# An eight-core graph-attention block with LoRA feed-forward: batch-norm statistics, matmuls without a use and another order of vector work

## The chip, the cores and the metric

The kernel runs on all eight cores of one Trainium2 chip, two of the sixteen batches on each; the cores do not exchange data. The metric is the device time of one execution in microseconds, that of the slowest core.

## The reference

Input x is 16 batches x 1024 nodes x 12 steps x 16 features. `xn` is x normalized over the 1024 nodes; U1, U2, U3, W1, W2, W3, be, bs, Ve, Vs, cheb (3 x 1024 x 1024) and Theta are inputs.

```python
xn = (x - mean(x, axis=1)) / sqrt(var(x, axis=1) + 1e-6)          # per batch, step and feature, over 1024 nodes
xp = transpose(xn, (0, 1, 3, 2))
lhs_t = einsum('bnft,n->btf', xp, U1) @ U2
rhs_t = einsum('f,bnft->bnt', U3, xp)
E = softmax(einsum('tu,buv->btv', Ve, sigmoid(lhs_t @ rhs_t + be)), axis=1)      # 12 x 12
x_tat = einsum('bnft,btu->bnfu', xp, E)
lhs_s = einsum('bnft,t->bnf', x_tat, W1) @ W2                     # 1024 x 12
rhs_s = einsum('f,bnft->btn', W3, x_tat)                          # 12 x 1024
S = softmax(einsum('nm,bmv->bnv', Vs, sigmoid(lhs_s @ rhs_s + bs)), axis=1)      # 1024 x 1024
rhs_c = einsum('kij,bij,bift->kbjft', cheb, S, x_tat)
x = x + transpose(relu(einsum('kbjft,kfo->bjot', rhs_c, Theta)))
t = tokens(x)                                                     # then a 1024-wide feed-forward with ten
t = t + ffn(layernorm(t))                                         # rank-4 adapters, of which the top 2 count
```

## The kernel before, in words

**Storage of numbers.** The large matmuls are made of float16 pairs: a factor is scaled by a power of two and split in a high half (`v_high`, `y_high`, `high`, ... on ScalarE) and a low half (what the high one leaves out: `v_low`, `y_low`, `low`, ... on VectorE, or on GpSimd), and three products of halves replace one. So each factor needs a power of two from its largest absolute value. That is taken per partition by VectorE (`v_max` in 16 pieces for Vs, `ch_max` for the three slices of the Chebyshev weights of a block); one matmul with a matrix of 1/1024 (`ones`) adds the partitions' maxima, and `power` makes a power of two of the sum.

**Head.** x lies in SBUF with nodes on partitions. TensorE transposes it (`transposes(g)`, line 1410; a group g is one batch and one half of the 192 step-feature pairs, 96 partitions x 1024) into two PSUM banks for each group. ScalarE copies each group to `xr` (`x_copy`, L1130) with its sum as a by-product, and for three groups squares it, centred, with a sum (`square`, L1137); VectorE does the fourth (L650, L651). TensorE makes the products of x with U (`u_products`, L1402, whose matrix has a column of ones that gives a sum too) and the sums of U (L1430). Then VectorE has the chain to `rs`, `nmean_pe` and `nmr` (L655 to L666): scale and shift of the normalization. With `nmr` ScalarE normalizes and splits x (`x_norm`, `x_high`), GpSimd makes the low halves (`xtl`, L438), and the chain of the small attention E goes to and fro between VectorE, TensorE and ScalarE (L672 to L708), with `v_max` (L591) in the gaps. From E come `klf` (L711, L713), its halves, the Theta factors `y_factor` (L340: groups 0 and 1 on VectorE, 2 and 3 on GpSimd), the low-rank matrices of the big attention (24 matmuls at L1472, `lr_high`, `lr_low` L723), the Y tiles (x times Theta factors, 16 of them, L1492, `y_high`, `y_low` L729) and the scaled halves of Vs (`v_low`, L597).

**Blocks.** S is worked through in eight column blocks q of 128, each with two units n (one for each batch). The logits of a pair of batches in a block are made with seven products of half size (M1 to M7, L1540, 12 matmuls each); a product's factors come from `add_bs` (L739) on the low-rank products `prod` (L1507), ScalarE's `tanh` and `scale`, GpSimd's combinations (L462 to L470) and the halves of each factor. VectorE adds the parts of the logits and takes their maxima (`first_sum` L797, `second_sum` L802, `max_11` L806, `logits_12` L811, `logits_22` L817, `logits_21` L823), ScalarE has the exponentials (L1268), TensorE transposes them (`exp_transposes`, L1567), VectorE multiplies by each Chebyshev slice (`mask`, L784), both halves are made (`high` on ScalarE, `low` L788 on VectorE), and TensorE does the three convolutions of a unit (`convolve`, L1578, 24 matmuls each). Block 0 has plain products (L1558). The Chebyshev slices of a block are three DMAs (`load_ch`, L363) into the place of the block before, each issued on SP's queue when `mask(n - 1, k)` is done; in the blocks 1 to 4 two pieces of the feed-forward weights (`load_piece`, L370), and in most a load of `bs`, stand behind them on the queue; a piece is issued when an earlier one's maximum is done.

**What sets the order.** Every engine's program is written out by hand, with semaphores: an engine works its list strictly in order. For VectorE the order within a block is the loop that begins with `mask(n - 1, 0)`; for TensorE it is the loop with `product(q, M1)`. The Chebyshev sum `ch_sum` (L1587) waits for the fourth `add_bs` too, since it uses the bank `p_a` of the low-rank products. `ch_scale` (L852 to L856) gives `mask` and `row_scale` (L834, L838) their factor.

After the last block come a sum for the layer norm, the gates and the feed-forward.

## Time and profile before

| quantity | value |
|---|---|
| time, median of 3 runs | 428.33 us (428.13 to 428.5) |
| the profiled execution, its own time | 430.97 us |
| its span on the slowest core (core 2) | 428.7 us |
| spans of cores 0 to 7 | 423.6, 424.7, 428.7, 428.2, 428.5, 427.4, 421.7, 424.3 us |
| busy on core 2: TensorE, VectorE, GpSimd, ScalarE | 376.3, 355.7, 218.4, 216.0 us |
| share of engines in the chain of waits that ended last | TensorE 53%, VectorE 29%, issue 9% |

The profiler watches one execution; the time of that execution is 2.3 us longer than the span of its slowest core. A busy TensorE is one with a matmul in its pipeline, at whatever clock. The granted clock is a share of the full 2.4 GHz. In a row, "x4" are instructions counted together, the number before the engine is their time from start to end (of one, if there is one), and a bracket at the end is idle time of the engine ahead of the row with what ended it. A float32 matmul counts as two instructions. DMA rows give the time of the issue, and below it the time from issue to landing.

### The profile page before, as it was taken

Reading aid. Unit: us, or ns where it says so; the run is one execution under the profiler, and the core shown is the slowest. Engines: PE = TensorE matmul, PEld = TensorE weight load, DVE = VectorE, ACT = ScalarE, POOL = GpSimd, SP = SyncE. Lnnn points to the kernel's source line nnn. Section 1 sums busy time; section 2 is a strip of 40 time slices with the busy share of each in tenths; the row PEclk is TensorE's granted clock in tenths of the full one; section 3 lists DMA queues with packets and bytes.
Section 4 is the critical chain, followed back from the end, with each engine's and each line's share of the span. In section 5 each row is a group of like instructions: output and inputs, shape, how many; then the busy total and the mean of one; then the engine's idle time right before and its main releaser. Section 6 shows DMA issues by size and latency. Waiting matters only on the chain.

```text
span 428.5 us, 7668 instructions; the slowest of 8 cores (421.7 to 428.7 us)
## 1 busy us (share of the span) xinstructions
PE 376.5 (88%) x2967; PEld 275.6 (64%) x2967; DVE 355.7 (83%) x578; ACT 216.0 (50%) x289; POOL 218.4 (51%) x167
## 2 busy tenths in 40 slices
PE   3933988699799999999999999999999797689897
PEld 3932555355665764864874874775675386579896
DVE  1689989977868998998998898898899998889722
ACT  2655795367534653662753563663644776540200
POOL 2036024477930860860680581389689779941400
PEclk9755799989599999999999999999999999859988
DMA  8930010305031143134116106105023840000202
GB/s 228 324 112 0 16 53 2 98 0 147 2 102 47 51 130 117 50 98 150 50 58 189 50 13 171 51 2 147 8 94 117 242 150 0 2 0 2 76 2 73
DMA packets 10922, 34.53 MB, mean 81 GB/s; under 512 B 1070, under 2 KB 3758, under 8 KB 10374
## 3 DMA queue, kind: packets, MB, share of 16 engines
q1 hardware_dynamic: 10886, 34.05, 26.2%
q8 instruction: 23, 0.38, 0.4%
q14 instruction: 13, 0.11, 0.1%
HBM read 32.28 MB, written 1.57 MB: 79 GB/s over the span
## 4 chain that ended last, share of the span: by engine, by line
PE 55%; DVE 29%; issue 9%; POOL 3%; ACT 2%; DMA 1%; DVEq 0%; SPq 0%; ACTq 0%
PE bank L1540 23%; PE bank L1578 11%; DVE main_arena L788 6%; PE bank L1713 5%; DVE main_arena L784 3%; PE bank L1492 3%; PE bank L1567 3%; DVE ch_scale L856 2%; PE bank L1472 2%; PE bank L1402 2%; PE bank L1410 2%; PE bank L1507 1%; DMA x<-in_x 1%; POOL vt_arena L448 1%; PE bank L1558 1%
## 5 line engine op out<-in xcount | busy, mean ns | idle before, releaser
L1540 PE MATMUL bank<-vt_arena,main_arena 128*128 128x512 f16 x588 | 132.3, 379 | 2.2 <-DVE row_arena L802 2.2
L456 POOL TENSOR_TENSOR main_arena<-main_arena 128x512 f16<-128x512 f32 x53 | 65.2, 1249 | 116.3 <-ACT main_arena L1227 98.3
L1578 PE MATMUL bank<-yx_arena,main_arena 128*128 128x192 f16 x1152 | 107.5, 254 | 11.1 <-DVE main_arena L788 8.6
L1578 PEld LDWEIGHTS bank<-yx_arena,main_arena 128*128 128x128 f16 x1152 | 99.6, 102 | 17.6 <-DVE main_arena L788 12.5
L1540 PEld LDWEIGHTS bank<-vt_arena,main_arena 128*128 128x128 f16 x588 | 56.6, 98 | 64.4 <-issue 2.7
L1261 ACT ACTIVATE main_arena<-main_arena 128x1024 f16<-128x1024 f32 x48 | 50.6, 1055 | 54.8 <-DVE main_arena L784 53.7
L788 DVE TENSOR_TENSOR main_arena<-main_arena 128x1024 f16<-128x1024 f32 x48 | 68.9, 1439 | 0.0
L784 DVE SCALAR_TENSOR_TENSOR main_arena<-ch_arena,ch_scale,bank 128x1024 f32<-128x1024 f32 x46 | 57.5, 1278 | 10.1 <-PE bank L1567 7.9
L1713 PE MATMUL bank<-vt_arena 128*128 128x192 f16 x384 | 38.5, 270 | 1.9 <-DVE vt_arena L335 1.9
L1713 PEld LDWEIGHTS bank<-vt_arena 128*128 128x128 f16 x384 | 37.0, 108 | 2.4 <-issue 2.2
L1211 ACT ACTIVATE main_arena<-main_arena 128x1024 f32<-128x1024 f32 x15 | 15.8, 1050 | 34.6 <-DVE main_arena L739 34.6
L1227 ACT ACTIVATE main_arena<-main_arena 128x512 f16<-128x512 f32 x51 | 29.4, 617 | 4.6 <-POOL main_arena L467 3.3
L1492 PE MATMUL bank<-yx_arena,ch_arena 96*128 96x288 f16 x192 | 25.5, 287 | 6.8 <-DVE yx_arena L729 5.3
L843 DVE TENSOR_REDUCE ch_max<-ch_arena 128x1 f32<-128x1024 f32 x23 | 27.8, 1208 | 0.0
L1492 PEld LDWEIGHTS bank<-yx_arena,ch_arena 96*128 96x128 f16 x192 | 18.2, 98 | 13.0 <-DVE yx_arena L729 6.5
L448 POOL TENSOR_TENSOR vt_arena<-main_arena,vt_arena 128x1024 f16<-128x1024 f32 x8 | 19.4, 2444 | 13.6 <-ACT vt_arena L1157 13.6
L739 DVE SCALAR_TENSOR_TENSOR main_arena<-bank,fac,main_arena 128x512 f32<-128x512 f32 x32 | 23.7, 745 | 0.3 <-PE bank L1507 0.3
L1558 PE MATMUL bank<-vt_arena,main_arena 128*128 128x512 f16 x96 | 23.5, 399 | 0.0
L438 POOL TENSOR_TENSOR ch_arena<-yx_arena,ch_arena 96x1024 f16<-96x1024 f32 x4 | 8.5, 2134 | 26.0 <-ACT ch_arena L1146 25.8
L501 POOL TENSOR_TENSOR vt_arena<-main_arena,vt_arena 128x1024 f16<-128x1024 f32 x8 | 17.5, 2199 | 3.0 <-ACT vt_arena L1285 2.9
L729 DVE SCALAR_TENSOR_TENSOR yx_arena<-bank,yx_arena 128x576 f16<-128x576 f32 x16 | 11.9, 752 | 7.0 <-ACT yx_arena L1177 7.0
L476 POOL TENSOR_TENSOR x<-conv,x 128x192 f32<-128x192 f32 x15 | 16.1, 1076 | 2.6 <-ACT conv L1275 2.6
(254 smaller groups left out, 557.5 us busy)
## 6 DMA issues: line engine op xcount, KB each, us to landing
ch_arena<-in_cheb SPq DMA_DIRECT2D x23, 512.0 KB, 5.2
main_arena<-in_vst SPq DMA_DIRECT2D x4, 1024.0 KB, 15.4
main_arena<-in_bs SPq DMA_DIRECT2D x8, 512.0 KB, 3.8
ch_arena<-in_wt SPq DMA_DIRECT2D x8, 512.0 KB, 5.3
main_arena<-in_wt SPq DMA_DIRECT2D x4, 1024.0 KB, 7.3
x<-in_x SPq DMA_DIRECT2D x2, 768.0 KB, 7.0
out<-ch_arena SPq DMA_DIRECT2D x8, 192.0 KB, 2.1
row_arena<-in_cheb SPq DMA_DIRECT2D x1, 512.0 KB, 21.3
```

The lines of the kernel that those rows point to most:

```text
L456: nc.gpsimd.tensor_tensor(sig[q % 2][:, SIG_AT[f], 1], src, sig[q % 2][:, SIG_AT[f], 0], ALU.subtract).then_inc(s["lo"], 1)
L739: nc.vector.scalar_tensor_tensor(z[:, i, h], src, fac[:, 0:1], bst[:, 4 * h:4 * h + 4, :].rearrange("p t v -> p (t v)"), ALU.mult, ALU.add ...
L784: nc.vector.scalar_tensor_tensor(pk[:, k % 2], ch_of(n // 2, k), chs[:, (n // 2) % 2, 0:1], p_ct, ALU.mult, ALU.mult).then_inc(s["pk"], 1)
L788: nc.vector.tensor_tensor(pkx[:, 1, k], pk[:, k % 2], pkx[:, 0, k], ALU.subtract).then_inc(s["pkl"], 1)
L843: nc.vector.tensor_reduce(chm[:, k:k + 1], ch_of(q, k), AX.XY, ALU.max, apply_absolute_value=True).then_inc(s["chmax"], 1)
L1227: nc.scalar.activation(sig[q % 2][:, SIG_AT[f], 0], src, ACT.Copy).then_inc(s["hi"], 1)
L1261: nc.scalar.activation(pkx[:, 0, k], pk[:, k % 2], ACT.Copy).then_inc(s["pkh"], 1)
L1492: last = nc.tensor.matmul(y_bank(n)[:, c, 0:KC // 2], xt[:, b, w, half, t * P:(t + 1) * P], kx[b][:, m, half, c * (KC // 2):(c + 1) * (KC ...
L1540: last = nc.tensor.matmul(p_l[:, b], sig[q % 2][:, SIG_AT[f], w, t * P:(t + 1) * P], vt[:, v, x, t], start=(start and t == 0 and w == 0 an ...
L1558: last = nc.tensor.matmul(p_l[:, b], sig[0][:, SIG_AT[f], w, t * P:(t + 1) * P], vt[:, v, x, t], start=(start and t == 0 and w == 0 and x ...
L1578: last = nc.tensor.matmul(p_d[:, i, 0:C], pkx[:, w, k, t], yx[:, i, t, m, k * C:(k + 1) * C], start=(t == 0 and k == 0 and w == 0 and m == 0),
L1713: nc.tensor.matmul(o_bank(j)[:, i], wx(2 * j + i)[:, w, c], zx[:, m, c, b * C:(b + 1) * C], start=(c == 0 and i == 0 and w == 0 and m == 0 ...
```

## The change

1. **Statistics.** VectorE takes mean and variance of each group from PSUM with `bn_stats` over each of the two banks and `bn_aggr` (`moments`); ScalarE's squares and by-product sums, VectorE's centred square of the fourth group, and the four small mean instructions are gone. `x_copy` is cut in two halves that alternate with the two `bn_stats` in the order of the banks. `nmr` no longer needs the U products.
2. **U's sums** are one reduce of VectorE and one matmul instead of eight.
3. **Matmuls without a use**, 128x256, float16, on the constant matrix (`keep_busy`): 30 before x arrives, 6, 5, 10 and 22 at four later places. The U products of batch 0 stand behind the transposes of group 1.
4. **Maxima of Vs.** None stand before `nmr` now. Eight stand in the chain of E, the others later, the last five behind `lr_low(0)`; the sum of Vs, and what hangs on it (`vsc`, `v_low`; ScalarE's `v_high` behind `y_high(0)`), comes after the low-rank products.
5. **GpSimd** makes the low halves of x in two pieces for each group, and its `y_factor` waits for `klf` (all four instructions of it) in place of `er`.
6. **Blocks 1 to 7.** The three `ch_max` stand behind `low(n - 1, 1)`, `low(n - 1, 2)` and the second `add_bs`; `ch_top` behind the third. `ch_sum` stands ahead of the first convolution, in a bank of its own (`p_chs`), without the wait for `z`.

The diff, cut to its core:

```diff
+                def moments(g):
+                    dve.wait_ge(s["tr"], g + 1)
+                    nc.vector.bn_stats(bn6[:, g, 0:6], x_t[g][0:HC, 1]).then_inc(s["bn"], 1)
+                    dve.wait_ge(s["cp"], 2 * g + 1)
+                    nc.vector.bn_stats(bn6[:, g, 6:12], x_t[g][0:HC, 0]).then_inc(s["bn"], 1)
+                    dve.wait_ge(s["bn"], 2 * g + 2)
+                    nc.vector.bn_aggr(mv[:, g], bn6[:, g]).then_inc(s["mv"], 1)
...
+                nc.vector.tensor_reduce(u_sum, ua.rearrange("p t c -> p c t"), AX.X, ALU.add).then_inc(s["usum"], 1)
...
-                nmean_(0)
-                for j in range(QT + 1):
-                    v_max(j)
-                nmean_(1)
-
-                dve.wait_ge(s["nmean"], 2)
-                link(nc.vector.tensor_scalar(centred, xr[:, G - 1], nmean[:, G - 1:G], None, ALU.add))
-                link(nc.vector.tensor_tensor_reduce(centred, centred, centred, 1.0, 0.0, ALU.mult, ALU.add, ss[:, G - 1:G]))
-                v_max(5)
-
-                dve.wait_ge(s["sq"], G - 1)
-                link(nc.vector.tensor_scalar(nv[:, :], ss[:, :], 1.0 / N, 1e-6, ALU.mult, ALU.add))
+                for g in range(G):
+                    moments(g)
+                dve.wait_ge(s["mv"], G)
+                link(nc.vector.tensor_scalar(nv[:, :], mv[:, :, 1], 1.0, 1e-6, ALU.mult, ALU.add))
...
                 def x_copy(g):
                     act.wait_ge(s["tr"], g + 1)
-                    nc.scalar.activation(xr[:, g].rearrange("p (a n) -> p a n", a=2), x_t[g][0:HC], ACT.Copy,
-                                         accum_out=xsum[:, g:g + 1]).then_inc(s["cp"], 1)
-
-                def square(g):
-                    act.wait_ge(s["cp"], g + 1)
-                    act.wait_ge(s["nmean"], g // 2 + 1)
-                    wait(act, s["sq"], g)
-                    nc.scalar.activation(junk, xr[:, g], ACT.Square, bias=nmean[:, g:g + 1], accum_out=ss[:, g:g + 1]).then_inc(s["sq"], 1)
+                    nc.scalar.activation(xr[:, g, 0:HN], x_t[g][0:HC, 0], ACT.Copy).then_inc(s["cp"], 1)
+                    act.wait_ge(s["bn"], 2 * g + 1)
+                    nc.scalar.activation(xr[:, g, HN:N], x_t[g][0:HC, 1], ACT.Copy).then_inc(s["cp"], 1)
...
+                def keep_busy(count):
+                    for _ in range(count):
+                        nc.tensor.matmul(bank[:, 4, 0:2 * P], ones16[:, 0:P], ones16, start=True, stop=True)
+
+                pe.wait_ge(s["memset"], 1)
+                keep_busy(30)
                 pe.wait_ge(s["keep"], 16)
                 transposes(0)
...
                     low(n - 1, 1)
+                    ch_max(q, 0)
                     second_sum(q)
                     if not last:
                         add_bs(q + 1, 0, 0)
                     low(n - 1, 2)
+                    ch_max(q, 1)
                     max_11(q)
                     if not last:
                         add_bs(q + 1, 0, 1)
-                    ch_max(q, 0)
+                    ch_max(q, 2)
+                    ch_top(q)
                     logits_12(q)
...
                 def ch_sum(q):
                     pe.wait_ge(s["chmax"], 4 * q + K + 1)
-
-                    pe.wait_ge(s["z"], min(4 * q + 8, 4 * NT))
-                    nc.tensor.matmul(p_a[:, 0:1], ones[:, :], chm[:, K:K + 1], start=True, stop=True,
+                    if q:
+
+                        pe.wait_ge(s["relu"], 2 * q - 1)
+                    else:
+                        pe.wait_ge(s["z"], 8)
+                    nc.tensor.matmul(p_chs if q else p_a[:, 0:1], ones[:, :], chm[:, K:K + 1], start=True, stop=True,
                                      skip_group_check=True).then_inc(s["chsum"], 1)
```

**Where instructions move.** VectorE in the head, from behind the small scales of the weights (L643) to the maxima that follow `nmr`, before:

```order
L618 TENSOR_SCALAR nmean<-xsum 96x2
L591 TENSOR_REDUCE vmax<-main_arena 128x1 x5
L618 TENSOR_SCALAR nmean<-xsum 96x2
L650 TENSOR_SCALAR main_arena<-yx_arena,nmean 96x1024
L651 ISA main_arena,ss<-main_arena 96x1024
L651 ISA ss 96x1
L591 TENSOR_REDUCE vmax<-main_arena 128x1
L655 TENSOR_SCALAR nv<-ss 96x4
```

and with the change, the same stretch:

```order
L625 BN_STATS ch_arena<-bank 96x6
L627 BN_STATS ch_arena<-bank 96x6
L629 BN_AGGR mean_var<-ch_arena 96x2
...
L629 BN_AGGR mean_var<-ch_arena 96x2
L659 TENSOR_SCALAR nv<-mean_var 96x4
```

The first three rows stand four times there, once for each group. Six maxima (L591, now L597) have left the stretch; ten of the sixteen stood behind `nmr`, and now all do.

TensorE in the head (L1405 are the transposes, L1397 the U products, L1433 the sums of U, L1411 the matmuls without a use), with the change:

```order
L1411 MATMUL bank<-ones_over_n 128x256 x30
L1405 MATMUL bank<-keep,x 96x128 x8
L1420 MATMUL bank<-amax,ones_over_n 128x4
L1405 MATMUL bank<-keep,x 96x128 x8
L1397 MATMUL bank<-ch_arena,x 96x18 x16
L1405 MATMUL bank<-keep,x 96x128 x16
L1433 MATMUL bank<-ch_arena,ones_over_n 96x18
L1397 MATMUL bank<-ch_arena,x 96x18 x16
L1411 MATMUL bank<-ones_over_n 128x256 x6
```

Before, all 32 transposes stood ahead of all 32 U products, and eight matmuls for the sums of U behind them.

VectorE in a block (q = 2, from `second_sum` on), before:

```order
L802 TENSOR_TENSOR row_arena<-bank,row_arena 128x512
L739 SCALAR_TENSOR_TENSOR main_arena<-bank,fac,main_arena 128x512
L788 TENSOR_TENSOR main_arena<-main_arena 128x1024
L806 TENSOR_REDUCE mx<-bank 128x1
L739 SCALAR_TENSOR_TENSOR main_arena<-bank,fac,main_arena 128x512
L843 TENSOR_REDUCE ch_max<-ch_arena 128x1
L811 ISA bank,mx<-bank,row_arena,mx 128x512
```

and with the change, the same stretch:

```order
L845 TENSOR_REDUCE ch_max<-ch_arena 128x1
L804 TENSOR_TENSOR row_arena<-bank,row_arena 128x512
L734 SCALAR_TENSOR_TENSOR main_arena<-bank,fac,main_arena 128x512
L790 TENSOR_TENSOR main_arena<-main_arena 128x1024
L845 TENSOR_REDUCE ch_max<-ch_arena 128x1
L808 TENSOR_REDUCE mx<-bank 128x1
L734 SCALAR_TENSOR_TENSOR main_arena<-bank,fac,main_arena 128x512
L845 TENSOR_REDUCE ch_max<-ch_arena 128x1
L849 TENSOR_REDUCE ch_max<-ch_max 128x1
L813 ISA bank,mx<-bank,row_arena,mx 128x512
```

All three maxima now stand ahead of `logits_12` (L811, now L813), where one stood before. On TensorE the sum of these maxima (L1587, now L1596) moves from behind the transposes (L1567) to ahead of the convolution (L1578, now L1584) before them.

## Rows read from the trace of the kernel before

**Rows 1.** Table of the cores.

```profile
core 6: 421.7 us, clock 0.947
```

**Rows 2.** Windows of core 2: us, busy PE, PEld, DVE, ACT, POOL; clock, DMA.

```profile
15.00:20.00 5.00, 5.00 (x43) 5.00 (x43) 4.37 (x9) 3.74 (x8) 0.00 (x0) 0.66 0.98 315
20.00:25.00 5.00, 4.20 (x27) 4.09 (x26) 3.12 (x22) 0.36 (x1) 0.00 (x0) 0.50 0.93 322
```

**Rows 3.** Transposes and U products in four stretches: duration ns, min/median/max.

```profile
L1410 PE MATMUL bank<-keep,x x8: 419/421/421, 7.3 to 8.8; 128*96 128x128 f32 x8
...
L1410 PE MATMUL bank<-keep,x x10: 272/304/421, 12.2 to 13.7; 128*96 128x128 f32 x10
...
L1402 PE MATMUL bank<-ch_arena,x x32: 181/238/238, 13.8 to 16.4; 128*96 128x18 f32 x32
...
L1402 PE MATMUL bank<-ch_arena,x x29: 326/326/326, 16.7 to 21.2; 128*96 128x18 f32 x29
```

**Rows 4.** Timeline of VectorE in the head: start us, us, instruction.

```profile
13.77 2.46 DVE L591 TENSOR_REDUCE vmax<-main_arena 128x1 f32<-128x512 f32 x4 [1.17 <-DMA main_arena<-in_vst]
...
18.33 1.22 DVE L651 CUSTOM_DVE_ANT_0 main_arena<-main_arena 96x1024 f32<-96x1024 f32 x1
...
24.45 0.16 DVE L666 TENSOR_TENSOR nmr<-nmean_pe,rs 96x4 f32<-96x4 f32 x1
...
29.33 2.08 DVE L691 TENSOR_SCALAR ch_arena<-tht 12x24 f32<-12x24 f32 x1
...
35.82 0.35 DVE L711 TENSOR_TENSOR main_arena<-ch_arena,main_arena 96x96 f32<-96x96 f32 x1
...
36.27 2.17 DVE L711 TENSOR_TENSOR main_arena<-ch_arena,main_arena 96x96 f32<-96x96 f32 x1
38.37 1.16 DVE L713 TENSOR_SCALAR main_arena<-main_arena,ch_arena 96x96 f32<-96x96 f32 x1
39.45 1.75 DVE L340 TENSOR_TENSOR yx_arena<-main_arena,ch_arena 96x576 f32<-96x576 f32 x1
...
57.90 0.75 DVE L729 SCALAR_TENSOR_TENSOR yx_arena<-bank,yx_arena 128x576 f16<-128x576 f32 x1
```

**Rows 5.** Chain of waits in block q = 4: start us, us, what.

```profile
223.07 7.77 PE bank L1540 x36
...
231.07 2.59 PE bank L1540 x12
...
239.51 1.98 PE bank L1578 x24
241.49 0.87 PE bank L1567 x8
...
256.86 0.65 PE bank L1540 x3
```

**Rows 6.** Timeline of TensorE: low-rank products, and the convolutions of block 4.

```profile
41.86 8.05 PE L1472 MATMUL bank<-ch_arena,main_arena 96*128 96x512 f16 x24 [5.55 <-DVE main_arena L744]
...
251.67 4.32 PE L1578 MATMUL bank<-yx_arena,main_arena 128*128 128x192 f16 x48 [0.64 <-DVE main_arena L788]
```

**Rows 7.** Timeline of VectorE in block q = 4.

```profile
233.69 0.69 DVE L806 TENSOR_REDUCE mx<-bank 128x1 f32<-128x512 f32 x1 [0.33 <-PE bank L1540]
...
240.60 1.21 DVE L843 TENSOR_REDUCE ch_max<-ch_arena 128x1 f32<-128x1024 f32 x1
...
243.35 1.03 DVE L856 SCALAR_TENSOR_TENSOR ch_scale<-ch_power,p 128x1 f32<-128x1 f32 x1
...
244.65 2.47 DVE L784 SCALAR_TENSOR_TENSOR main_arena<-ch_arena,ch_scale,bank 128x1024 f32<-128x1024 f32 x2
```

**Rows 8.** Timeline of GpSimd in block q = 4.

```profile
247.15 2.26 POOL L470 TENSOR_TENSOR main_arena<-main_arena 128x512 f32<-128x512 f32 x1
```

**Rows 9.** Issues of the Chebyshev slices in block 4, with their time to landing.

```profile
L363 SPq DMA_DIRECT2D ch_arena<-in_cheb x3: 328/328/328, 224.4 to 228.2; - x3
...
DMA to landing us min/median/max: 6.2/7.5/7.6
```

More of the change, by code:

```diff
@@ L213, in metaformer_program @@
         chs = sb("ch_scale", [P, 2, 2])
-        ss, xsum, nmean, nmean_pe, nv, nb, ng, nh, rs, nmr = (sb(n, [HC, G]) for n in "ss xsum nmean nmean_pe nv nb ng nh rs nmr".split())
-        centred = main_a[0:HC, o_sig0:o_sig0 + N]
+        nmean, nv, nb, ng, nh, rs, nmr = (sb(n, [HC, G]) for n in "nmean nv nb ng nh rs nmr".split())
+        mv = sb("mean_var", [HC, G, 2])
         att_at = [o_zs]
@@ L227, in metaformer_program @@
         sgt = pack_spare(T, BL, 64)
+        lo_spare = 4 * N + PACK_W + BL * 64
+        u_sum = cut(ch_a, lo_spare, 18)
+        bn6 = ch_a[0:HC, lo_spare + 18:lo_spare + 18 + G * 12].rearrange("p (g e) -> p g e", g=G)
+        ones16 = ones[:, :].bitcast(f16)
         zt = sb("zt", [T, BL, T])
@@ L285, in metaformer_program @@
         p_vsum = bank[:, 5, 0:1]
+        p_chs = bank[:, 6, C:C + 1]
         p_wt = bank[0:3, 3, P:2 * P]
         p_wall = bank[:, 3, 2 * P:2 * P + 3]
-        names = ("const keep memset am sumA tr cp uq uas nmean sq chain rs nmr qt qs dg rg rgs prodE zt tanhE sg tanh0 sig0 el emx eex erc etr erep er "
+        names = ("const keep memset am usum sumA tr cp bn mv uq uas chain nmr qt qs dg rg rgs prodE zt tanhE sg tanh0 sig0 el emx eex erc etr erep er "
                  "xn xth xtl klf klh kll kf kf1 kh klx lr lrh lrl y yh yl vmax vsum vsc vh vl vls vs vc bs "
@@ L437, in _ @@
                     pool.wait_ge(s["xth"], g + 1)
[L438 to L439 removed]
+                    for c in (slice(0, HN), slice(HN, N)):
+                        nc.gpsimd.tensor_tensor(xt[:, g // 2, 1, g % 2, c], xr[:, g, c], xt[:, g // 2, 0, g % 2, c], ALU.subtract).then_inc(s["xtl"], 1)
+                pool.wait_ge(s["klf"], 2 * BL)
                 for g in (2, 3):
@@ L1181, in _ @@
                     x_copy(g)
-                for g in range(G - 1):
-                    square(g)
                 x_norm(0)
@@ L1422, in _ @@
                 transposes(3)
-                pe.wait_ge(s["const"], 16)
-                pe.wait_ge(s["cp"], 1)
-                u_products(0)
+                pe.wait_ge(s["cp"], 4)
+                pe.wait_ge(s["bn"], 4)
+                pe.wait_ge(s["usum"], 1)
+                nc.tensor.matmul(p_uas[0:HC, 0:18], ones[:, 0:HC], u_sum, start=True, stop=True).then_inc(s["uas"], 1)
                 u_products(1)
-                pe.wait_ge(s["cp"], 2)
-                for t in range(NT):
-                    last = nc.tensor.matmul(p_uas[0:HC, 0:18], ones[:, 0:HC], ua[:, t, :], start=(t == 0), stop=(t == NT - 1))
-                last.then_inc(s["uas"], 1)
-                pe.wait_ge(s["cp"], G)
+                pe.wait_ge(s["cp"], 2 * G)
+                pe.wait_ge(s["bn"], 2 * G)
+                keep_busy(6)
                 pe.wait_ge(s["dg"], 1)
@@ L1458, in _ @@
                 last.then_inc(s["erep"], 1)
-                pe.wait_ge(s["vmax"], VPIECES + 1)
-                nc.tensor.matmul(p_vsum, ones[:, :], vmax[:, VPIECES:VPIECES + 1], start=True, stop=True).then_inc(s["vsum"], 1)
+                keep_busy(22)
                 pe.wait_ge(s["kll"], 1)
                 for b in range(BL):
-                    pe.wait_ge(s["xtl"], 2 * b + 2)
+                    pe.wait_ge(s["xtl"], 4 * b + 4)
                     for q in range(2):
@@ L1475, in _ @@
                     last.then_inc(s["lr"], 1)
+                pe.wait_ge(s["vmax"], VPIECES + 1)
+                nc.tensor.matmul(p_vsum, ones[:, :], vmax[:, VPIECES:VPIECES + 1], start=True, stop=True).then_inc(s["vsum"], 1)
                 def y(n):
```

83 lines of the change are left out of this document (41 added, 42 removed).

## The prediction

> **What bounds the kernel now.** I read the table of the cores first, then the chain of waits that ended last, then the busy time in windows for the head, then the timelines of VectorE, TensorE and GpSimd for the head and for one block. The profile is of core 2, the slowest (span 428.7 us in an execution of 430.97); core 6 needed 421.7 us for the same program [rows 1]. The work falls into three parts: a head up to about 60 us, a first block with plain products up to 121.5, seven blocks q = 1 to 7, and a tail.
>
> In the head two things stand out. TensorE's granted clock is 0.66 and then 0.50 (1.2 GHz, half of 2.4): it falls in the middle of busy work [rows 2], and the low-rank products take 8.05 us for 24 matmuls [rows 6]. And VectorE is hardly ever idle from 25 us on: its rows show long instructions that do little, 2.08 us for a 12x24 tensor, 2.17 us for 96x96, 1.75 us for 96x576 [rows 4]. The same 96x96 form took 0.35 us just before [rows 4]; in each case GpSimd was within one of its 2.2 us subtractions, and the VectorE row ends as that one ends. I call this a port wait. So in the head TensorE's slowness counts only where VectorE waits for it; the end of the head is VectorE's last piece there, the low half of Y tile 3 at 57.90 [rows 4].
>
> In a block TensorE is the bound. The chain gives its pieces [rows 5]: three products 7.77; three times a product for `add_bs` and a product, 0.22 + 2.59; 0.22; a convolution 1.98; transposes 0.87; the Chebyshev sum 0.13; two convolutions 3.96; a product 2.59; three convolutions 5.94; transposes 0.87: 32.76 us, and the block takes 256.86 - 223.07 = 33.79. The 1.03 us left are waits for VectorE's `low(n, 1)`, of which 0.64 shows as idle [rows 6]. Its cause lies 10 us back: the third Chebyshev maximum ends at 241.81, the sum and the scale follow, and the last instruction of the scale takes 1.03 us on one column, of which I put 0.9 down to GpSimd, so that the first `mask(n, 0)` starts at 244.65 [rows 7].
>
> **The head, part by part.**
> 1. Statistics from PSUM. Added on VectorE: 8 bn_stats of 512 columns, 4 bn_aggr, and a reduce for U's sums. No row shows a bn_stats. From below: a reduce over one PSUM bank of 128x512, 0.69 us, with the next instruction 0.61 behind its start [rows 7]; from above: the custom square-and-sum, 1.22 us for 1024 columns [rows 4], which as a two-pass form on 512 would also be 1.2. I take it to be like the reduce, which also reads one bank once and writes next to nothing: 0.66 us, so 5.3. bn_aggr on 12 numbers is a short instruction, between 0.16 (the small ones) and 0.35: 0.2 each, 0.8. The reduce 0.25. Removed: the centring 0.75, the square-and-sum 1.3 with its accumulator read, four small mean instructions 0.6. VectorE gains 3.8 us of work in all. ScalarE loses three squares (4.0 us), which ran beside TensorE's 7.7 us of U products and ended nothing.
> 2. nmr, the last statistic. It is late because the U products (64 instructions, 7.66 us) and eight more (16 instructions, 2.57 us) run before it. After the change it needs only the statistics: VectorE is free at 10.4; it takes the statistics of groups 0 and 1 until 13.4; TensorE has U products of batch 0 (32 instructions at the pace of 82 ns at which they started at 13.8 [rows 3]: 2.6 us) from 11.9 to 14.5, transposes of groups 2 and 3 to 16.3; VectorE's statistics end at 18.6; fifteen chained instructions of some 0.19 give 21.5, where it now ends at 24.61 [rows 4]. That is 3.1 us sooner.
> 3. But after nmr VectorE has 16 pieces of V's maxima to do, not 10: six at 0.62 (four took 2.46 [rows 4]), 3.7 us. Port waits: 5.7 us now (1.9, 1.8, 0.9 and 1.1 of the 2.08, 2.17, 1.16 and 1.75 us instructions [rows 4]). The subtractions are cut in halves of 1.1 us and GpSimd's `y_factor` comes later; four waits of at most one half each: 3.7 us, 2.0 saved. New waits: TensorE's sum of V's maxima now stands behind them and ahead of Y tile 0, so `y_low(0)`, `v_low(0)` each wait for ScalarE: 1.2 us. Sum for the end of the head: -3.1 + 3.7 - 2.0 + 1.2 = -0.2 us.
> 4. Idle matmuls. 30 before x arrives (at most 30 x 0.213 at the low clock, 6.4 us from 1.0 to 7.4; x lands at 7.2), then 6, 5, 10 and 22, all beside waits of TensorE. They cost nothing unless they run late; the low-rank products drop from 8.05 to about 5.2 us (24 at the 216 ns of the 512-column matmuls in the blocks [rows 5]), and nothing is gained by that, as VectorE is busy with maxima until 45 us when they are done. What they do decide is the pace of U products and transposes in point 2.
>
> Here the rows say something on transposes. The first eight took 421 ns each, the last ten a median of 304 and a least of 272 [rows 3]: TensorE quickened while it did nothing but transposes. The Trainium skill (TensorE: Matmul & The Clock Gate, Part 4: PE-mode transpose) says that the high clock does not engage for transposes, as they do not count as busy in the same way. By the rows the transposes of a group cost 0.9 us at the high clock; by the rule the two groups behind the U products would cost 1.5 each, 1.2 us more in nmr. The trace speaks against it, by those 272 ns.
>
> **The blocks.** VectorE's order: the three Chebyshev maxima (1.21 each) move up, to behind `low(n-1,1)`, `low(n-1,2)` and the maximum of C11; TensorE's sum moves ahead of the convolution. Counted from the block's first matmul (222.91): `low(n-1,1)` ends at 7.2; maximum 8.3; second_sum 8.9; add_bs 9.6; low 10.8; maximum 11.9; C11 12.5; add_bs 13.2; maximum and top 14.5; logits 15.4; add_bs 16.1 (its result at 16.3); logits 16.4 to 17.0; add_bs 17.7; scale in five steps of 0.19 to 18.6. TensorE's transposes end at 19.7, so `mask(n,0)` can start at 19.7, or at 20.1 with a port wait, where it starts at 21.74 now. That takes away the 1.03. In return TensorE waits for the third add_bs: its product is due at 16.2 and has its bank at 16.3: 0.1. Block: 32.9.
>
> Two things stand against all of it. (a) The slices land late. The first is issued at 1.5 and lands 7.5 us later, at 9.0, because two weight pieces are ahead of it [rows 9]; it is wanted at 7.2. Such pieces precede blocks 2, 3 and 4. In the new order the pieces are released 0.8 us sooner, so it lands at some 8.2 and I count 8.0, since part of what is ahead is gone by then: 0.8 us that VectorE waits and hands on to TensorE's third add_bs. Net for these blocks: 1.03 - 0.1 - 0.8 = 0.1. (b) GpSimd's fourth combination of the next block's factors starts at 247.15 [rows 8], 24.2 into the block, so the first, three times 1.35 before it, at 20.2, when ScalarE's `scale` has ended. That `scale` comes 0.9 later, behind an exponential that comes later; so three combinations end at 25.1 without a port wait and at 27.1 with two (the fourth took 2.26 instead of some 1.27 [rows 8]). ScalarE's `high(n,2)` (1.1) stands behind the factor that needs the third (0.6), and TensorE wants the low half of it at 30.1: by VectorE's own order it ends at 29.2, with the two waits at 31.2. I take the middle, 0.55 lost of 0.93, 0.4 gained, in blocks 1, 5, 6 and 7; in 2 to 4 nothing. Sum: -1.6 us.
>
> **Total** -0.2 - 1.6 = -1.8 against 430.97, or 429.2; that execution stands 2.6 above the median of the runs, 428.33, so in their measure 426.5. Since the head's sum is nearer to its upper end on the slowest core (clock), I put it 0.4 higher: **426.9 us**. A change under 0.2% (0.86 us) could not be told from none.
>
> **Rivals.**
> - *Everything fits* (chance 0.21). The slices land in time, GpSimd's port waits fall kindly: seven blocks at 0.93 give 6.5 us: 421.8. For it: the third slice, with less ahead of it, took 6.2 us [rows 9]. Against: six waits would all have to vanish.
> - *VectorE's head is the bound and the clock is low when it matters* (0.23), the one on the slow side. TensorE stops after the transposes of group 1, at 9.3, for 2.6 us until the statistics of group 0 are done. If it is at 1.2 GHz then, the 32 U instructions take 163 ns each instead of 82 (29 of them spread over 4.5 us after 16.7 [rows 3]), 2.5 us, and the two transposes 0.6 each: nmr 3.0 us later and the head 2.8 us longer than now. It decides as soon as these cost more than 0.2 + 1.6. Time: 428.3 + 2.8 - 0.8 (blocks at half their gain) = 430.3. For it: the clock fell at 16.6 in mid U products, after they had run under 3 us; against it: 30 matmuls go ahead.
> - *Moved, not removed* (0.10). Block waits return as waits of TensorE for add_bs and `high(n,2)`, the head is even: 428.3.
> - *Transposes keep the clock low*, the rule above (0.06): 1.2 us in the head less the blocks' 1.6: 428.0.
> - The forecast (0.40) has its own range of 425.5 to 428.2; 0.34 of it is faster than 427.47.
>
> Faster by over 0.2%: 0.34 + 0.21 = 0.55. Within: 0.06 + 0.10 + 0.06 = 0.22. Slower: 0.23. Range: from the kind case, 421.8, to somewhat above the slow one, 431.0 (bn_stats at 1.2 us would add up to 2.6, and is held by it except together with the slow rival).
>
> **What would show it.** nmr done at 21.5 (24.5 in the slow rival); bn_stats rows of 0.66; `y_low(3)` at about 57.8; a block 33.3 to 33.7 long; before the second sum a VectorE wait of some 0.8 us for a DMA in blocks 2 to 4 and none in 5 and 6; the first mask of a row 19.7 to 20.1 into the block. I am wrong in the mechanism if the head ends more than 2 us sooner, that is if VectorE was not its bound, or if a block is below 33.0 or above 33.9.

## The result, and the profile after the change

The changed kernel took 430.43 us (median of seven runs), the kernel before 428.33: a ratio of 1.0048, 95% interval 1.0028 to 1.0067. It is slower by half a per cent, where a gain of 0.3% was forecast. One of the seven runs (472.26 us) had a lower clock on the cores of one die; the ratio leaves it out.

The spans of the two profiled executions hide this: core 0 is the slowest now with 427.7 us, against 428.7 before. So the executions were cut in three pieces for every core: up to the first matmul of block 1 (M1), from there to the last row of the products (L1540, now L1546), and the tail. The table has the means of eight cores, each value read from its core's timeline.

| us, mean of 8 cores | nmr starts | `y_low(3)` ends | M1 of block 1 | blocks 1 to 7 | tail |
|---|---|---|---|---|---|
| before | 23.9 | 57.9 | 120.4 | 228.7 | 76.8 |
| with the change | 24.7 | 64.5 | 127.5 | 224.2 | 74.1 |

The blocks gained 4.5 us, the start of block 1 came 7.0 us later. The tail of the one execution of before was long (74.1 to 75.4 in the thirteen others, none of which touches the tail), and that is most of the 2.6 us by which it stood above its median.

The windows of core 0 with the change, which answer to [rows 2] (the third figure from the end is the granted clock):

```profile
15.00:20.00 5.00, 5.00 (x31) 4.86 (x31) 1.07 (x2) 0.94 (x2) 0.00 (x0) 0.53 1.00 333
20.00:25.00 5.00, 5.00 (x33) 4.99 (x31) 4.27 (x20) 1.43 (x3) 0.00 (x0) 0.50 1.00 335
...
50.00:55.00 5.00, 5.00 (x22) 3.17 (x21) 2.44 (x10) 1.69 (x2) 0.00 (x0) 0.50 0.07 20
```

The last of them is new: at 50 to 55 us the Y tiles are made, and the kernel before had 1.00 there on every core. The instructions by line, as in [rows 3]:

```profile
L1405 PE MATMUL bank<-keep,x x8: 272/273/286, 8.1 to 8.9; 128*96 128x128 f32 x8
...
L1405 PE MATMUL bank<-keep,x x16: 421/421/427, 17.0 to 20.2; 128*96 128x128 f32 x16
...
L1397 PE MATMUL bank<-ch_arena,x x32: 229/238/327, 13.5 to 16.8; 128*96 128x18 f32 x32
```

The 30 matmuls without a use do quicken the first transposes (272 ns where it was 421). But the clock falls within the U products, and the transposes of groups 2 and 3, now behind them, take 421 ns each. On cores 3 and 6 it fell before them, while TensorE stood still: there all 32 U products of batch 0 took 5.28 us, where they took 2.82 us before the change on every core. VectorE's timeline on core 0, as in [rows 4]:

```profile
18.93 0.69 DVE L625 BATCH_NORM_STATS2 ch_arena<-bank 96x6 f32<-96x512 f32 x1 [4.08 <-PE bank L1405]
...
24.96 0.16 DVE L663 TENSOR_TENSOR nmr<-nmean,rs 96x4 f32<-96x4 f32 x1
...
29.84 1.13 DVE L690 TENSOR_SCALAR ch_arena<-tht 12x24 f32<-12x24 f32 x1 [0.49 <-ACT tht L1184]
...
45.97 3.04 DVE L597 TENSOR_REDUCE vmax<-main_arena 128x1 f32<-128x512 f32 x5
...
50.26 0.15 DVE L754 COPY v_scale<-bank 128x1 f32<-128x1 f32 x1
...
53.35 0.76 DVE L724 SCALAR_TENSOR_TENSOR yx_arena<-bank,yx_arena 128x576 f16<-128x576 f32 x1 [2.06 <-ACT yx_arena L1174]
...
57.26 3.68 DVE L603 SCALAR_TENSOR_TENSOR vt_arena<-main_arena,v_scale,vt_arena 128x1024 f16<-128x1024 f32 x3 [0.28 <-ACT vt_arena L1154]
...
64.16 0.76 DVE L724 SCALAR_TENSOR_TENSOR yx_arena<-bank,yx_arena 128x576 f16<-128x576 f32 x1
```

VectorE waits 4.08 us for the transposes of group 2, `nmr` is no sooner, and the low half of Y tile 3 ends at 64.92 (on core 2 before at 58.65). The scale of Vs comes at 50.26. On core 2 before it came at 42.39, and the low halves of Vs (`v_low`) followed:

```profile
42.39 0.14 DVE L748 COPY v_scale<-bank 128x1 f32<-128x1 f32 x1
...
44.72 3.68 DVE L597 SCALAR_TENSOR_TENSOR vt_arena<-main_arena,v_scale,vt_arena 128x1024 f16<-128x1024 f32 x3
```

So this work on Vs was done beside the low-rank products. It now stands between the low halves of the Y tiles (57.26 above), and there VectorE also waits for ScalarE, 3.18 us in four waits from 51 to 58. TensorE on core 0, as in the first of [rows 6]:

```profile
40.13 5.35 PE L1475 MATMUL bank<-ch_arena,main_arena 96*128 96x512 f16 x24 [0.43 <-DVE main_arena L739]
49.26 0.46 PE L1481 MATMUL bank<-vmax,ones_over_n 128*128 128x1 f32 x2 [3.77 <-DVE vmax L750]
49.59 5.92 PE L1498 MATMUL bank<-yx_arena,ch_arena 96*128 96x288 f16 x24
...
64.39 3.04 PE L1498 MATMUL bank<-yx_arena,ch_arena 96*128 96x288 f16 x12 [4.63 <-DVE main_arena L734]
```

The low-rank products took 5.35 us, not 8.05. Then TensorE stood for 3.77 us until VectorE had the last five maxima of Vs, its clock fell, and the first two Y tiles took 5.92 us for 24 matmuls, which took 3.10 before.

The chain of waits through block q = 4, as in [rows 5], is TensorE alone:

```profile
229.30 7.77 PE bank L1546 x36
...
245.51 0.33 PE bank L1513 x4
245.84 0.17 PE bank L1596 x2
246.01 2.00 PE bank L1584 x24
248.01 0.87 PE bank L1573 x8
...
262.25 0.43 PE bank L1546 x2
```

That is 32.95 us for the block (33.79 before). The fourth product for `add_bs` took 0.33 for 0.22, the 0.1 that was forecast. Counted from one M1 to the next, in the mean of the cores, the blocks q = 1 to 5 took 32.9 to 33.1 us (33.8 before), and the one from q = 6 to 7 took 34.6, as before. And VectorE, as in [rows 7]:

```profile
247.66 0.15 DVE L858 SCALAR_TENSOR_TENSOR ch_scale<-ch_power,p 128x1 f32<-128x1 f32 x1
...
248.92 2.47 DVE L786 SCALAR_TENSOR_TENSOR main_arena<-ch_arena,ch_scale,bank 128x1024 f32<-128x1024 f32 x2 [0.76 <-PE bank L1573]
```

The scale is ready early, its last instruction takes 0.15 us instead of 1.03, and the first mask starts 19.8 us into the block, when TensorE's transposes are done (forecast: 19.7 to 20.1; before: 21.7).

### The profile page after: what moved, and what is told of

It is laid out like the page before. It is cut to its first block, busy times and chain, and to the rows that moved or that the text cites. A ratio compares the mean times of both kernels' runs of the same rounds, so it can differ in the third digit from the quotient of the medians.

```text
span 427.7 us, 7789 instructions; the slowest of 8 cores (423.3 to 427.7 us)
## 1 busy us (share of the span) xinstructions
PE 387.5 (91%) x3026; PEld 280.6 (66%) x3026; DVE 356.4 (83%) x585; ACT 213.1 (50%) x283; POOL 225.9 (53%) x171
## 4 chain that ended last, share of the span: by engine, by line
PE 56%; DVE 27%; issue 9%; ACT 4%; DMA 2%; POOL 1%; SPq 0%; DVEq 0%; ACTq 0%
PE bank L1546 22%; PE bank L1584 18%; PE bank L1722 4%; PE bank L1498 3%; DVE main_arena L790 3%; PE bank L1573 3%; DMA ch_arena<-in_pack 2%; DVE vt_arena L603 2%; DVE ch_max L845 1%; PE bank L1513 1%; DVE main_arena L786 1%; POOL vt_arena L454 1%; DVE yx_arena L724 1%; DVE vmax L597 1%; PE bank L1564 1%
## 5 line engine op out<-in xcount | busy, mean ns | idle before, releaser
L1546 PE MATMUL bank<-vt_arena,main_arena 128*128 128x512 f16 x588 | 132.3, 379 | 1.0 <-DVE row_arena L804 1.0
L462 POOL TENSOR_TENSOR main_arena<-main_arena 128x512 f16<-128x512 f32 x53 | 70.8, 1358 | 115.5 <-ACT main_arena L1218 91.7
L1584 PE MATMUL bank<-yx_arena,main_arena 128*128 128x192 f16 x1152 | 105.2, 253 | 6.9 <-DVE main_arena L790 4.5
L1584 PEld LDWEIGHTS bank<-yx_arena,main_arena 128*128 128x128 f16 x1152 | 100.1, 101 | 10.6 <-DVE main_arena L790 6.0
L1546 PEld LDWEIGHTS bank<-vt_arena,main_arena 128*128 128x128 f16 x588 | 56.6, 98 | 63.1 <-issue 1.4
L790 DVE TENSOR_TENSOR main_arena<-main_arena 128x1024 f16<-128x1024 f32 x48 | 71.7, 1496 | 1.6 <-ACT main_arena L1256 1.6
L1498 PE MATMUL bank<-yx_arena,ch_arena 96*128 96x288 f16 x192 | 31.1, 326 | 8.7 <-DVE main_arena L734 4.6
L1722 PE MATMUL bank<-vt_arena 128*128 128x192 f16 x384 | 35.2, 256 | 1.9 <-DVE vt_arena L340 1.9
L1722 PEld LDWEIGHTS bank<-vt_arena 128*128 128x128 f16 x384 | 33.7, 102 | 2.4 <-issue 2.1
L1498 PEld LDWEIGHTS bank<-yx_arena,ch_arena 96*128 96x128 f16 x192 | 20.7, 111 | 17.4 <-DVE yx_arena L724 5.2
L454 POOL TENSOR_TENSOR vt_arena<-main_arena,vt_arena 128x1024 f16<-128x1024 f32 x8 | 19.4, 2444 | 14.9 <-ACT vt_arena L1154 14.9
L444 POOL TENSOR_TENSOR ch_arena<-yx_arena,ch_arena 96x512 f16<-96x512 f32 x8 | 9.0, 1154 | 25.5 <-ACT ch_arena L1143 25.5
L1174 ACT ACTIVATE yx_arena<-bank 128x576 f16<-128x576 f32 x16 | 10.2, 644 | 22.1 <-PE bank L1498 22.0
L1564 PEld LDWEIGHTS bank<-vt_arena,main_arena 128*128 128x128 f16 x96 | 10.3, 108 | 12.3 <-issue 3.8
```

The source lines that it names most:

```text
L454: nc.gpsimd.tensor_tensor(vt[:, f, 1, 2 * h:2 * h + 2], vstage[:, src, 2 * h:2 * h + 2], vt[:, f, 0, 2 * h:2 * h + 2], ALU.subtract).then_ ...
L462: nc.gpsimd.tensor_tensor(sig[q % 2][:, SIG_AT[f], 1], src, sig[q % 2][:, SIG_AT[f], 0], ALU.subtract).then_inc(s["lo"], 1)
L790: nc.vector.tensor_tensor(pkx[:, 1, k], pk[:, k % 2], pkx[:, 0, k], ALU.subtract).then_inc(s["pkl"], 1)
L1498: last = nc.tensor.matmul(y_bank(n)[:, c, 0:KC // 2], xt[:, b, w, half, t * P:(t + 1) * P], kx[b][:, m, half, c * (KC // 2):(c + 1) * (KC ...
L1546: last = nc.tensor.matmul(p_l[:, b], sig[q % 2][:, SIG_AT[f], w, t * P:(t + 1) * P], vt[:, v, x, t], start=(start and t == 0 and w == 0 an ...
L1564: last = nc.tensor.matmul(p_l[:, b], sig[0][:, SIG_AT[f], w, t * P:(t + 1) * P], vt[:, v, x, t], start=(start and t == 0 and w == 0 and x ...
```

## Experiments

Twelve kernels in three sets, each timed against the kernel before. M1, `nmr` and `kll` (the low half of `klf`, done) are means of the eight cores of one execution. Three kernels with the same head (before, the blocks alone, the sum late) have M1 at 120.4, 120.0 and 119.5, so a difference of less than 1 us in it says nothing by itself. First the two halves of the change apart.

**Blocks alone.** The kernel before with part 6 of the change and nothing else:

```diff
                     low(n - 1, 1)
+                    ch_max(q, 0)
                     second_sum(q)
...
+                    ch_sum(q)
                     convolve(n - 1, (0,))
                     exp_transposes(n)
-                    ch_sum(q)
```

 

> The kernel before with only the new order in the blocks (Chebyshev maxima sooner, their sum ahead of the convolution in a bank of its own). Theory H (the blocks gain what the trace of the change shows, 2 to 5.6 us from the first to the last product of the blocks, and all of the loss is in the head): M1 of block 1 starts at about 120.5 as before, and the time is 423 to 426 us. Rival B (the order in the blocks only gains because the head leaves something else late): 428.


Measured: 423.4 us, ratio 0.9883 (0.9851 to 0.9916). M1 of block 1 at 120.0 in the mean, blocks 223.9, as theory H expected.

**Head alone.** The change with its part 6 undone, so the same lines the other way round. 

> The change with the old order in the blocks, so the head part alone. Theory H: M1 of block 1 starts at 126 to 130 as with the whole change, the blocks take 33.8 each again, and the time is 432 to 436 us. Rival B: about 430.4, as with the whole change.


Measured: 435.69 us, ratio 1.0185 (1.0159 to 1.0211); M1 at 127.3, blocks 228.7. The two add up: -1.17% and +1.85% make +0.7%, with both +0.5%. So the cause of the loss lies in the head, and the blocks gain by themselves.

**More matmuls without a use, before the Y tiles.**

```diff
+                keep_busy(34)
                 pe.wait_ge(s["vmax"], VPIECES + 1)
                 nc.tensor.matmul(p_vsum, ones[:, :], vmax[:, VPIECES:VPIECES + 1], start=True, stop=True).then_inc(s["vsum"], 1)
```

> The whole change, with 34 more matmuls without a use between the low-rank products and the sum of V's maxima, where TensorE idles 3.8 us. Theory C (the Y tiles are late because TensorE's clock falls in that idle time): the first 24 matmuls of Y take 3.1 us and not 4.8 to 5.9, M1 of block 1 starts at 122 to 124, and the time is 426 to 428 us. Rival V (the scale of V, at 50.3 to 51 us where it was at 42.4 before, holds up y_low, v_low and the first products whatever the clock): M1 stays at 125 to 129 although the clock is high, time 429 to 430.


Measured: 428.25 us, ratio 1.0003 (0.9979 to 1.0026). TensorE on core 1:

```profile
46.91 3.88 PE L1411 MATMUL bank<-ones_over_n 128*128 128x256 f16 x34
50.85 0.38 PE L1482 MATMUL bank<-vmax,ones_over_n 128*128 128x1 f32 x2
51.10 3.36 PE L1499 MATMUL bank<-yx_arena,ch_arena 96*128 96x288 f16 x24
...
63.55 3.04 PE L1499 MATMUL bank<-yx_arena,ch_arena 96*128 96x288 f16 x12 [4.88 <-DVE main_arena L734]
```

The Y tiles are fast again, 3.36 us, and M1 moved from 127.5 to 125.5 only, between what C and V expected. The fallen clock is worth 2 us at most (`nmr`, ahead of the added matmuls, was 0.6 sooner in this execution too); 5 us of the loss are elsewhere. TensorE still stops for 4.88 us behind them, and the next Y tile is slow (12 matmuls in 3.04).

**Vs in its old order.** Maxima, sum, scale and halves of Vs as before the change; four maxima between the statistics of groups 1 and 2; the rest of the change stays.

```diff
                 for g in range(G):
                     moments(g)
+                    if g == 1:
+                        for j in range(4):
+                            v_max(j)
...
+                pe.wait_ge(s["vmax"], VPIECES + 1)
+                nc.tensor.matmul(p_vsum, ones[:, :], vmax[:, VPIECES:VPIECES + 1], start=True, stop=True).then_inc(s["vsum"], 1)
                 keep_busy(22)
                 pe.wait_ge(s["kll"], 1)
```

> The whole change, but V's maxima, their sum, the scale and the halves of V stand in the old order (four maxima in VectorE's idle time between the statistics of group 1 and 2, the rest before the low-rank products). Theory V: M1 of block 1 is back at 120 to 121, the blocks keep their gain, time 422 to 425. Theory C: the same if the Y tiles follow the low-rank products without a pause, so this run does not part C from V, but it parts both from rival S (the statistics and the order of U products are what costs the time): S expects M1 at 125 or later, since nmr still ends at 24.3 to 25.6.


Measured: 425.44 us, ratio 0.9957 (0.9929 to 0.9985). M1 at 123.6 in the mean (120.4 to 126.1): neither V's 120 to 121 nor S's 125. The order of Vs is worth 3.9 us and 3.1 remain. `nmr` started at 25.3, and the idle matmuls (those without a use) brought a stop of their own; on core 6:

```profile
43.05 5.35 PE L1479 MATMUL bank<-ch_arena,main_arena 96*128 96x512 f16 x24
48.24 3.10 PE L1499 MATMUL bank<-yx_arena,ch_arena 96*128 96x288 f16 x24
54.13 1.03 PE L1514 MATMUL bank<-main_arena 128*128 128x128 f16 x8 [2.78 <-DMA main_arena<-main_arena]
54.96 5.62 PE L1499 MATMUL bank<-yx_arena,ch_arena 96*128 96x288 f16 x24
```

The fast low-rank products bring the first two Y tiles forward, but the next work hangs on a transfer that VectorE's `lr_low(0)` releases. TensorE waits 2.78 us, its clock falls, and tiles 2 and 3 take 5.62 us.

The second set took the idle matmuls out, and put the transposes first.

**The change without idle matmuls.** 

```diff
-                keep_busy(30)
...
-                keep_busy(22)
```

The three calls between them are gone too. 

> The whole change without any of the matmuls without a use. Theory C2 (they do not pay: they bring the low-rank products to the high clock only for TensorE to wait for VectorE, and to fall to the low clock again for the Y tiles): the low-rank products take about 8 us again and end at 48 to 49, the Y tiles follow with a high clock (3.1 us for 24), and the time is 427 to 430 us, not slower than the whole change. Rival K (they hold the clock where it counts, for nmr and the chain of E): nmr a microsecond or more later than 25, time 432 or more.


Measured: 432.26 us, ratio 1.0119 (1.0090 to 1.0148), `nmr` at 26.0, M1 at 129.6. Theory C2 missed here and rival K held: within the whole change the idle matmuls save 2 us, 1.3 of it at `nmr`. The Y tiles took 3.4 to 4.8 us for 24 also without them, since TensorE waits for the late maxima in either case.

**Vs in its old order, without idle matmuls.** 

> As e4_old_v without the matmuls without a use. Theory C2: the low-rank products take 8 us and not 5.4, all Y tiles 3.1 us for 24 (in e4 the second group took 4.3 to 5.9), y_low(3) at 60 to 61 and M1 of block 1 at 120 to 122: 422.5 to 424.5 us. Rival K: nmr at 26 or later and 427 us.


Measured: 424.51 us, ratio 0.9922 (0.9903 to 0.9941). All Y tiles 3.1 us for 24, `y_low(3)` at 60.1 and M1 at 122.3 in the mean. The low-rank products and the Y tiles went as C2 expected: although `nmr` was 0.9 later than with the idle matmuls (26.2), M1 was 1.3 sooner. The interval of the time overlaps that of the run before (0.9929 to 0.9985), so a gain in time is not shown.

**Transposes first.** As the run with Vs in its old order, with:

```diff
                 transposes(1)
+                transposes(2)
+                pe.wait_ge(s["chain"], 1)
+                transposes(3)
                 pe.wait_ge(s["const"], 16)
                 pe.wait_ge(s["cp"], 2)
                 pe.wait_ge(s["bn"], 2)
                 u_products(0)
-                transposes(2)
-                pe.wait_ge(s["chain"], 1)
-                transposes(3)
```

> As e4_old_v with all transposes ahead of the U products, as before the change. Theory S (TensorE's stop of 2.6 us ahead of the U products, for the copy and the statistics of group 0, is what lets its clock fall and makes the statistics of groups 2 and 3 late): nmr at 22.5 to 23.5, M1 1.5 us sooner than in e4, 423 to 424.5 us. Rival: nmr stays at 25 because VectorE's four maxima of V stand ahead of group 2, time as e4, 425.4.


Measured: 422.35 us, ratio 0.9872 (0.9846 to 0.9898); `nmr` at 22.3 where it was 25.3, M1 at 119.6 where it was 123.6. TensorE's order is worth 3.0 us at `nmr` and 3.9 at M1, more than theory S asked. Whether it works by the clock, as that theory says, is for the next run.

**Transposes first, without idle matmuls.** 

> Both: transposes first and no matmuls without a use. Theory C2 with S: 421 to 423.5 us, the best of these four and about as good as or better than the new blocks alone (423.4). If both rivals hold: 427.


Measured: 421.31 us, ratio 0.9842 (0.9818 to 0.9867), M1 at 119.1. TensorE on core 7:

```profile
9.84 4.86 PE L1406 MATMUL bank<-keep,x 128*96 128x128 f32 x24
14.54 2.82 PE L1398 MATMUL bank<-ch_arena,x 128*96 128x18 f32 x32
...
39.55 7.92 PE L1474 MATMUL bank<-ch_arena,main_arena 96*128 96x512 f16 x24 [4.72 <-DVE main_arena L747]
47.31 3.10 PE L1494 MATMUL bank<-yx_arena,ch_arena 96*128 96x288 f16 x24
```

The transposes run through without a stop, the U products of batch 0 after them at 82 ns apiece, and the slow low-rank products end with TensorE quick again and no pause before the Y tiles. `nmr` started at 22.5, as with the idle matmuls (22.3), although the first 16 transposes had medians of 417 to 421 ns here and of 273 there. So `nmr` was late in the change because the transposes of groups 2 and 3 stood behind a stop and the U products; once they stand first their pace does not matter to it.

The third set tested single terms.

**All maxima of Vs behind nmr.** As the last, with:

```diff
                     moments(g)
-                    if g == 1:
-                        for j in range(4):
-                            v_max(j)
```

and these four in the gaps of the chain of E. 

> As e8_tfirst_nokeep, with the four maxima of V that stand ahead of the statistics of group 2 moved behind nmr, into the chain of E. Theory D (from nmr to the low half of the factors VectorE's own work is what counts, so a maximum costs its 0.6 us on either side): nmr 2.4 us sooner, at 20.2, but kll again at 39 and the time 421 to 422. Rival E (the chain of E has gaps for them): kll at 37 to 38, time 419.5 to 420.5.


Measured: 420.57 us, ratio 0.9815 (0.9756 to 0.9874): the best of all, with `nmr` at 20.3, `kll` at 38.2 (39.2 in the run before) and M1 at 117.6. It lies between D and E: of the 2.2 us that `nmr` gained, 1.0 was left at `kll`. The interval does not part its time from the last run's.

**Y tile 0 ahead of the sum.** The change, with:

```diff
-                pe.wait_ge(s["vmax"], VPIECES + 1)
-                nc.tensor.matmul(p_vsum, ones[:, :], vmax[:, VPIECES:VPIECES + 1], start=True, stop=True).then_inc(s["vsum"], 1)
...
                 y(0)
+                pe.wait_ge(s["vmax"], VPIECES + 1)
+                nc.tensor.matmul(p_vsum, ones[:, :], vmax[:, VPIECES:VPIECES + 1], start=True, stop=True).then_inc(s["vsum"], 1)
                 y(1)
```

 

> The whole change with Y tile 0 ahead of the sum of V's maxima on TensorE. Theory C and V: tile 0 starts at 45 to 46 right behind the low-rank products at the high clock, so TensorE's wait for the sum is half as long, but the scale of V comes no sooner (50 to 51) and holds up y_low(0) no longer: M1 of block 1 at 123.5 to 126, time 426.5 to 429. Rival (only the scale of V counts, not where TensorE waits): 430.4 as with the whole change.


Measured: 429.22 us, ratio 1.0021 (0.9992 to 1.0051), M1 at 127.1. Tile 0 started at 44.4 to 46.8 and was fast, but TensorE stopped behind it instead, on core 0 for 2.31 us until the maxima were done and for 1.38 us more until the scale of Vs was. M1 moved by 0.3: the rival held on M1, and the time can't be told from that of the change.

**GpSimd in halves.** Blocks as changed, and of the head only:

```diff
-                    nc.gpsimd.tensor_tensor(xt[:, g // 2, 1, g % 2], xr[:, g], xt[:, g // 2, 0, g % 2], ALU.subtract).then_inc(s["xtl"], 1)
-                pool.wait_ge(s["er"], 1)
+                    for c in (slice(0, HN), slice(HN, N)):
+                        nc.gpsimd.tensor_tensor(xt[:, g // 2, 1, g % 2, c], xr[:, g, c], xt[:, g // 2, 0, g % 2, c], ALU.subtract).then_inc(s["xtl"], 1)
+                pool.wait_ge(s["klf"], 2 * BL)
```

> The new order in the blocks and, of the head part, only GpSimd's subtractions in two pieces and its later y_factor. The prediction's term: VectorE's waits behind GpSimd fall from 5.7 us to 3.7, so kll 1 to 2 us sooner than in e1 relative to nmr (17.35 us from nmr to kll's end there), and 422 to 423 us. Rival: the waits only change their place, 423.4 as e1.


Measured: 422.36 us, ratio 0.9839 (0.9786 to 0.9893). From `nmr` to the end of `kll` it was 15.56 us on every core where it is 17.35 in the run of the blocks alone. VectorE on core 1:

```profile
28.08 1.13 DVE L693 TENSOR_SCALAR ch_arena<-tht 12x24 f32<-12x24 f32 x1
...
35.11 1.23 DVE L713 TENSOR_TENSOR main_arena<-ch_arena,main_arena 96x96 f32<-96x96 f32 x1
```

These took 2.08 and 2.17 us in [rows 4]. With half the subtraction on GpSimd, half the stall is left: that VectorE waits there for GpSimd's running instruction is shown by this. M1 came 0.6 us sooner than with the blocks alone, which is within the scatter, and the intervals of the two times overlap.

**The sum of the maxima late.** Blocks as changed, but:

```diff
-                    ch_sum(q)
                     convolve(n - 1, (0,))
                     exp_transposes(n)
+                    ch_sum(q)
                     convolve(n - 1, (1, 2))
```

 

> The new order in the blocks with the sum of the Chebyshev maxima at its old place on TensorE, behind the first convolution and the transposes (in the new bank, without the wait for z). Theory M (the sooner maxima give the gain, the sum could stand at either place): the first mask of a row starts at 20.8 us into the block instead of 19.7, still early enough for TensorE: 423 to 424.5 us. Rival P (the place of the sum gives it): the scale waits for it until 19.5, blocks of 33.4 and 426 us or more.


Measured: 428.58 us, ratio 1.0011 (0.9982 to 1.0039), blocks 229.0. The chain in block 4 of core 1, which starts at 224.13:

```profile
243.42 0.13 PE bank L1591 x2
...
250.04 2.24 DVE main_arena L789
252.28 0.04 issue
252.33 2.15 PE bank L1579 x24
```

Theory M missed on the time, rival P held: the first mask starts at 245.00, some 21 us into the block (M's 20.8), but that is not early enough: `low(n, 1)` is late again, and the block takes 33.4. Sooner maxima alone give 0.4 us in such a block (33.79 before) and nothing in all: on seven cores maxima waited for a slice to land in blocks 2 to 4, up to 1.5 us at a time, and such blocks took up to 35.0. The sooner sum without the sooner maxima was not tried, as it would have to wait for them.

## Why the prediction was wrong

The step that failed is the head. Forecast was -0.2 us at its end, measured some +6.5 (the low half of Y tile 3, mean of the cores) and +7.0 at M1. Two terms of its sum carry this: `nmr`, at -3.1, came at +0.8, and the new waits for the sum of Vs, at 1.2, come to 4.0 (an estimate: 6.5 less 0.8 for `nmr` and 3.7 for the six maxima, plus the 2.0 of the port waits). Point by point, by its own steps.

- **Statistics.** Right in size: `bn_stats` took 0.64 to 0.70 us, forecast 0.66; `bn_aggr` 0.20.
- **nmr 3.1 us sooner: failed.** It came 0.8 later, done at 24.9 in the mean and not at 21.5. VectorE began the statistics at 11.0, not at 10.4. The step took the U products and the transposes behind them at the high pace; the clock fell to half before or within the products. They took 4.4 us in the mean (2.6 in the forecast) and the transposes 3.6 (1.8). The slow rival named this place and nearly this time, 24.5, and I gave it 0.23, as the 30 matmuls ahead spoke against it. They helped only until 10.8 on core 0; a stop of 2.61 us followed. Its price of a slow group of transposes, 1.5 us, was too low: the first eight took 1.91 us before the change too. Transposes first, with the new statistics, gave `nmr` at 22.3 with Vs' four maxima ahead of it and 20.3 without, 3.5 sooner than before: the statistics were worth the 3.1 us, their place in TensorE's order was not.
- **The new waits, 1.2 us: failed.** They came to some 4. The sum had VectorE wait a little for ScalarE around the late scale of Vs. It lacked that the scale would come 8 us later than before, so that work on Vs that stood beside the low-rank products now stands between the low halves of the Y tiles. And it lacked that TensorE, having ended the low-rank products 4 us sooner, would stand idle for 3.8 us and make the Y tiles at half its clock. I had written that nothing is gained by the faster products, and did not ask what the idle time behind them costs. The runs price it at M1: up to 2.0 us for the clock in the Y tiles, 3.9 for the order of Vs (which holds the clock's part), and, with Vs in its old order, 3.9 for the place of the transposes (3.2 without idle matmuls).
- **Idle matmuls cost nothing and decide the pace: in part.** They save 2 us in the change. With Vs in its old order M1 was 1.3 us later with them and with the transposes first 0.5; neither shows in the times, whose intervals overlap.
- **Port waits, 2.0 us saved: right.** 1.8 measured by itself. One of the four rows was misread: the 1.75 us of L340 ran beside GpSimd's `y_factor` (2.29 us for two from 38.29), not beside a subtraction.
- **Blocks, -1.6 us: under-sized.** Measured is -4.5. The sooner mask came as forecast, and undisturbed blocks gained the 0.93 of the plain sum (32.9 us). The prediction had set a block below 33.0 as a sign that its mechanism is wrong, and that sign came: what failed are the two things set against the gain, which hardly came. The slices (a) landed in blocks 2 to 4 after a median of 3.8 to 4.3 us on core 0 (5.8 to 6.9 before) and of 5.8 to 6.4 on core 2 (6.8 to 7.5 before). A maximum waited for one on five cores, some 6 us in all eight together, and only some 2 of it in blocks 2 to 4; the rest is in block 7. On core 2, which waited most:

```profile
L845 DVE TENSOR_REDUCE ch_max<-ch_arena x21: 1202/1211/1220, 132.9 to 343.4; 128x1 f32<-128x1024 f32 x21
its engine sat idle before it (us, times) until:
  DMA ch_arena<-in_cheb: 2.0, 3
```

  And the low half of `high(n, 2)` (b) ended 29.3 us into the block, at the lower end of the 29.2 to 31.2 that I gave, ahead of its 30.1. I had read the landing on one core and from one block. The block from q = 6 to 7 kept its 34.6 and gained nothing; why is open.
- **The range** held the time, and the slow rival's 430.3 is close to it, but by two errors that cancel: its blocks were 3.7 us too slow and its head 4.2 us too fast.
- **The rule on transposes.** On rows: eight transposes behind the 30 matmuls had a median of 273 ns, and with the transposes first the 16 of batch 1 on core 2 had 273 too; without idle matmuls, after some 24 at 421 ns the last ones came down to 272 with nothing but transposes before them. So the high clock does serve transposes here, and a run of them alone comes up to it. The Trainium skill (TensorE: Matmul & The Clock Gate, Part 4: PE-mode transpose) has it that the high clock does not engage for them; this case's traces do not agree. The transposes of groups 2 and 3 were slow for what stood before them: right behind group 1 the same ones took 273 ns.

One thing is open: what sets the moment at which the clock falls (16.6 us on core 2 before the change, within the U products; with it within those of batch 0 on six cores and ahead of them on two) was not tried.

## What to carry to other kernels

Speeding up a stage ahead of one that waits for another engine gives an idle stretch, and here TensorE made the next stage at half the clock after it: ask of each faster piece what stands idle behind it. Ask too what a moved piece stood beside: the work on Vs ran beside the low-rank products before, and between the Y tiles it held them up. Where the order can be changed so that real work runs through, idle matmuls add nothing that shows (421.3 us without any, 422.4 with them, where the intervals just overlap). And when a change has independent parts, time them apart: one part gave 1.2% here and the other took 1.9%.
